# Sums of the heads' projection weights: made per step on VectorE, or once on GpSimd and kept in DRAM

**Profiler page.** How to read it: one execution, slowest core, us unless ns; L and a number is a source line. 1 busy time by engine, 2 the same in 40 slices (tenths; PEclk the granted TensorE clock), 3 DMA queues, 4 the chain that set the end, 5 groups by cost and what they waited for, 6 DMA issues and landing times. The chain is left out here.

```text
span 981.0 us, 14021 instructions
## 1 busy us (share of the span) xinstructions
PE 869.5 (89%) x4848; PEld 716.1 (73%) x4848; DVE 718.3 (73%) x1008; ACT 427.7 (44%) x1078; POOL 378.6 (39%) x264
## 2 busy tenths in 40 slices
PE   4688989886999998999978999999695989999977
PEld 4576767654788886888757888888584878787755
DVE  6878888885654457444448888888878978888856
ACT  3689898883333342333333333333341333333220
POOL 1345354453200000000316556566743556555243
PEclk9799999997999999999979999999798999999989
DMA  7000000000132333333112222222022122222002
GB/s 271 23 23 1 23 0 0 1 1 1 63 119 94 99 91 102 113 112 96 53 65 91 107 84 107 106 108 106 41 108 108 42 106 105 109 106 110 2 11 86
DMA packets 19863, 73.49 MB, mean 75 GB/s; under 512 B 3824, under 2 KB 3824, under 8 KB 15856
## 3 DMA queue, kind: packets, MB, share of 16 engines
q1 hardware_dynamic: 19824, 72.99, 20.6%
HBM read 70.88 MB, written 2.10 MB: 74 GB/s over the span
## 5 line engine op out<-in xcount | busy, mean ns | idle before, releaser
L376 POOL TENSOR_TENSOR a_p<-a_p,a_rinv 128x1024 f32<-128x1024 f32 x64 | 94.7, 1501 | 124.3 <-DVE a_rinv L545 124.3
L145 POOL TENSOR_TENSOR a_wq0l<-a_q_raw,a_wq0h 128x768 fp32r<-128x768 f32 x32 | 62.6, 1974 | 167.3 <-ACT a_wq0h L140 167.3
L416 ACT ACTIVATE a_p<-a_sc,a_nmax 128x256 f32<-128x256 f32 (+1 forms) x256 | 112.9, 449 | 16.7 <-DVE a_nmax L539 15.6
L145 POOL TENSOR_TENSOR a_wq1l<-a_q_raw,a_wq1h 128x768 fp32r<-128x768 f32 x32 | 63.4, 2006 | 90.0 <-ACT a_wq1h L140 90.0
L973 DVE SCALAR_TENSOR_TENSOR f_gated<-f_th,f_ps_g 128x512 f32<-128x512 f32 x28 | 19.2, 687 | 98.2 <-ACT f_th L899 98.2
L1278 DVE TENSOR_TENSOR early<-a_ps_p,early 128x1536 f32<-128x1536 f32 (+2 forms) x48 | 58.5, 1220 | 18.9 <-PE a_ps_p L222 17.2
L899 ACT ACTIVATE f_th<-f_ps_g 128x512 f32<-128x512 f32 x28 | 16.7, 597 | 120.3 <-PE f_ps_u L222 120.3
L1324 DVE TENSOR_TENSOR a_wsum<-a_wsum,a_p_raw 128x512 f32<-128x512 f32 x32 | 62.3, 1948 | 1.1
L702 PE MATMUL a_ps_t<-ident,a_p 128*128 128x128 f32 x384 | 56.5, 285 | 3.4 <-ACT a_pt_k L441 3.4
L1285 DVE TENSOR_REDUCE a_sc<-early 128x12 f32<-128x1536 f32 (+2 forms) x48 | 58.1, 1211 | 0.6
L702 PEld LDWEIGHTS a_ps_t<-ident,a_p 128*128 128x128 f32 x384 | 44.6, 145 | 15.4 <-issue 9.9
(11 more groups left out here) (327 smaller groups left out, 2890.0 us busy)
## 6 DMA issues: line engine op xcount, KB each, us to landing
a_q_raw<-wqkv SPq DMA_DIRECT2D x15, 1536.0 KB, 7.7
a_p_raw<-wproj SPq DMA_DIRECT2D x16, 1024.0 KB, 4.8
gu_raw<-ffn SPq DMA_DIRECT2D x28, 512.0 KB, 4.1
early<-ffn SPq DMA_DIRECT2D x28, 256.0 KB, 2.6
a_xs<-hidden SPq DMA_DIRECT2D x4, 512.0 KB, 3.9
x<-hidden SPq DMA_DIRECT2D x1, 2048.0 KB, 13.3
out<-l_y SPq DMA_DIRECT2D x8, 256.0 KB, 2.2
a_q_raw<-wqkv SPq DMA_DIRECT2D x4, 384.0 KB, 3.4
```

The lines of the kernel that those rows point to most:

```text
L145: self.nc.gpsimd.tensor_tensor(self.wq2[e][1][:, kc, :], self.q_raw[:, kc, :], self.wq2[e][0][:, kc, :].bitcast(F32), ALU.subtract).then_i ...
L376: nc.gpsimd.tensor_tensor(p[:, c % 2, :, :], p[:, c % 2, :, :], spread(rinv[:, c % 2, t, :], 2, p.shape[-1]), ALU.mult).then_inc(done, 1)
L416: last = nc.scalar.activation(p[:, c % 2, j, :], s[:, c % 2, j, :], ACT.Exp, bias=nmax[:, c % 2, j:j + 1], accum_out=rsum[:, c % 2, t, j:j ...
```

**Timings so far.**

| What | Value |
|---|---|
| Time, median of 3 runs | 979.13 us |
| Profiled execution: its time, and its span | 982.71 us, 981.0 us |
| Busy over the span: TensorE, VectorE, ScalarE, GpSimd | 869.5, 718.3, 427.7, 378.6 us |
| Feed-forward, 300 to 350 us: TensorE, VectorE, GpSimd busy | 50.00, 23.96, 0.00 of 50 us |
| First half's steps, 600 to 650 us: TensorE, VectorE, GpSimd busy | 49.97, 43.91, 30.47 of 50 us |
| Half boundary, 750 to 800 us: TensorE, VectorE, GpSimd busy | 35.65, 41.71, 26.50 of 50 us |
| Second half's steps, 850 to 900 us: TensorE, VectorE, GpSimd busy | 47.00, 43.48, 30.28 of 50 us |
| VectorE's adds of the weight sums: first of a step (16), the others (32) | median 954 ns, mean 1948 ns |

**Reference program.**

```python
q = qkv[:, :, :, :Q_PER_GROUP, :].reshape(S, B, NUM_HEADS, HEAD_DIM)
k = qkv[:, :, :, Q_PER_GROUP, :]
v = qkv[:, :, :, Q_PER_GROUP + 1, :]
...
scores = jnp.einsum('bhsd,bhtd->bhst', q, k) * scale
causal = jnp.tril(jnp.ones((S, S), dtype=bool))
scores = jnp.where(causal, scores, jnp.finfo(scores.dtype).min)
attn = jax.nn.softmax(scores, axis=-1)
out = jnp.einsum('bhst,bhtd->bhsd', attn, v)
out = out.transpose(2, 0, 1, 3).reshape(S, B, NUM_HEADS * HEAD_DIM)
return jnp.einsum('sbe,he->sbh', out, weight_proj)
```

**Patch.** The three adds of each group run on GpSimd during the feed-forward, once for all 16 steps: it loads a group's four blocks into p_raw, adds them, and stores the sum to a scratch in DRAM. In the second attention p_raw is five blocks wide, and the fifth is loaded from the scratch by a transfer of its own.

```diff
-        self.q_raw, self.p_raw = sb("q_raw", [P, KC, QKV]), sb("p_raw", [P, QG, D])
+        self.q_raw, self.p_raw = sb("q_raw", [P, KC, QKV]), sb("p_raw", [P, QG + 1, D])
+        self.sums = nc.dram_tensor("a1_weight_sums", (G1, P, D), F32, kind="Internal").ap()
...
-            sp.dma_start(gw.p_raw[:], wproj[0]).then_inc(gw.p_in, 16)
+            sp.wait_ge(sum_out, 16 * G1)
+            sp.dma_start(gw.p_raw[:, 0:QG, :], wproj[0]).then_inc(gw.p_in, 16)
+            sp.dma_start(gw.p_raw[:, QG, :], gw.sums[0]).then_inc(gw.p_in, 16)
...
+            def weight_sums():
+                for g in range(G1):
+                    raw, out = gw.p_raw, wsum[:, g % 2, :]
+                    if g >= 1:
+                        pool.wait_ge(sum_sb, 3 * g)
+                    pool.dma_start(raw[:, 0:QG, :], wproj[g]).then_inc(sum_in, 16)
+                    pool.wait_ge(sum_in, 16 * g + 16)
+                    if g >= 2:
+                        pool.wait_ge(sum_out, 16 * (g - 1))
+                    nc.gpsimd.tensor_tensor(out, raw[:, 0, :], raw[:, 1, :], ALU.add).then_inc(sum_sb, 1)
+                    for j in range(2, QG):
+                        pool.wait_ge(sum_sb, 3 * g + j - 1)
+                        nc.gpsimd.tensor_tensor(out, out, raw[:, j, :], ALU.add).then_inc(sum_sb, 1)
+                    pool.wait_ge(sum_sb, 3 * g + 3)
+                    pool.dma_start(gw.sums[g], out).then_inc(sum_out, 16)
...
+            weight_sums()
             for half in range(2):
                 for i in range(T // 2):
                     power(2 * half + i + 2, pair_tmp["ve"], pair_tmp["rstd"], 2)
...
                     sp.wait_ge(wp_lo, PROJ * n)
-                    sp.dma_start(p_raw[:], wproj[g]).then_inc(p_in, 16)
+                    sp.dma_start(p_raw[:, 0:QG, :], wproj[g]).then_inc(p_in, 16)
+                    sp.dma_start(p_raw[:, QG, :], gw.sums[g]).then_inc(p_in, 16)
...
                 if j == 0:
-                    act.wait_ge(p_in, 16 * n + 16)
-                if j == QG:
-                    act.wait_ge(wsum_sb, 3 * n + 3)
-                raw = p_raw[:, j, :] if j < QG else wsum[:]
-                nc.scalar.activation(wp2[e][0][:, j, :], raw, ACT.Copy).then_inc(wp_hi, 1)
+                    act.wait_ge(p_in, 32 * n + 32)
+                nc.scalar.activation(wp2[e][0][:, j, :], p_raw[:, j, :], ACT.Copy).then_inc(wp_hi, 1)
...
-            def weight_sum(n):
-                dve.wait_ge(p_in, 16 * n + 16)
-                if not (isinstance(n, int) and n == 0):
-                    dve.wait_ge(wp_lo, PROJ * n)
-                nc.vector.tensor_tensor(wsum[:], p_raw[:, 0, :], p_raw[:, 1, :], ALU.add).then_inc(wsum_sb, 1)
-                for j in range(2, QG):
-                    dve.wait_ge(wsum_sb, 3 * n + j - 1)
-                    nc.vector.tensor_tensor(wsum[:], wsum[:], p_raw[:, j, :], ALU.add).then_inc(wsum_sb, 1)
...
                     sums(n, i)
-                    if i == 0:
-                        weight_sum(n)
```

More of the change, by code:

```diff
@@ L817, in feed_forward0 @@
         d2 = [[sb(f"d{e}{i}", [P, D], F32R) for i in "hl"] for e in range(2)]
+        wsum = sb("wsum", [P, 2, D])
         th, gated, h = sb("th", [P, T * P]), sb("gated", [P, T * P]), sb("h", [P, T * P])
@@ L831, in feed_forward0 @@
         w_ps, w_sb = sem("w_ps"), sem("w_sb")
+        sum_in, sum_sb, sum_out = sem("sum_in"), sem("sum_sb"), sem("sum_out")
         dve_own = sem("dve_own")
@@ L1087, in attention1 @@
         q_raw, p_raw, wq2 = gw.q_raw, gw.p_raw, gw.wq2
-        wsum = sb("wsum", [P, D])
         wp2 = [[sb(f"wp{e}{i}", [P, PROJ, D], F32R) for i in "hl"] for e in range(2)]
@@ L1107, in attention1 @@
         zt_ps, zt_hi, zt_lo, dt_ps, dt_hi, dt_lo = (sem(n) for n in ("zt_ps", "zt_hi", "zt_lo", "dt_ps", "dt_hi", "dt_lo"))
-        d_sb, wsum_sb = sem("d_sb"), sem("wsum_sb")
+        d_sb = sem("d_sb")
         v0_hi, v0_lo, v0_kept = sem("v0_hi"), sem("v0_lo"), sem("v0_kept")
@@ L1148, in p_low @@
                 pool.wait_ge(wp_hi, PROJ * n + j + 1)
-                raw = p_raw[:, j, :] if j < QG else wsum[:]
-                nc.gpsimd.tensor_tensor(wp2[e][1][:, j, :], raw, wp2[e][0][:, j, :].bitcast(F32),
+                nc.gpsimd.tensor_tensor(wp2[e][1][:, j, :], p_raw[:, j, :], wp2[e][0][:, j, :].bitcast(F32),
                                         ALU.subtract).then_inc(wp_lo, 1)
```

**Outcome.** The changed kernel took 1009.37 us (median of 4 runs, 1006.02 to 1011.33) beside 979.08 us for the kernel before (median of 4 runs): a ratio of 1.03, 95% interval 1.0267 to 1.0333, so 3% slower. The profiled execution took 1008.84 us, with a span of 1007.1 us, 26.1 us more than the profiled span before (the medians lie 30 us apart).

What follows compares the result with a forecast made beforehand. It took the ring of loads, rounding and GpSimd's subtractions to set second-half steps, with TensorE as long in the first half; 979 - 16 (edges) + 6 (ring) + 2 (feed-forward) = 971 us, 8 times in 10 between 962 and 979.

Steps and rivals of the forecast that it cites:

- a ring that sets the step: Second half: weight loads, ScalarE's rounding and GpSimd's subtractions set the step, 24.4 us, 9.55 of it GpSimd idle behind the load.
- GpSimd gets back some 0.6 us: Attention steps: GpSimd's pair of subtractions beside VectorE's adds took 4.27 us, the pair before 3.63; some 0.6 us returns.
- The transfer's price: Between p_raw and q_raw, a third transfer of 256 KB takes about 1.3 us more at q_raw's rate.
- where TensorE is as long as the ring: First half: ring growth counts only half of the +0.7 us set for each of six second-half steps; 6 us back together.
- the 16 us at the edges: Where VectorE's chain is alone (step 0, end of first half, step 8, last step), removing the adds gains about 16 us.
- step 0: First attention step: TensorE waits 4.49 us for the product behind the sum, counted as gain.
- the end of the first half: Half boundary: a TensorE wait of 4.64 us, counted as gain where VectorE's chain is alone.
- The wait of 12.08 us: Step 8: its late end and the norm behind make TensorE wait 12.08 us, perhaps 4.5 by the sum.
- the last step: End of the attention: two of the adds take 2.38 us, worth about 2 us.
- The feed-forward: Eight groups of loads, adds and stores need roughly 90 of 115 us in its first half; slowing VectorE may cost 2 us.
- The way to the other side that was named: Load issues and extra bytes add 1.5 us to the ring in 14 steps, 21 us: 984 us; slower had chance 0.12.

**Why the prediction was wrong.**

It forecast 971 us, 8 faster; the kernel became 30 us slower. The main cause: with VectorE's adds gone, its products of softmax weights and values ran beside GpSimd's last five subtractions of a step, where both engines read SBUF and hold each other up, and these subtractions belong to the ring that sets the step. Of the 34 us between the forecast and the profiled difference of 26, some 20 lie in the steady steps and 15 at the edges.

What it got right: the loads of weights, ScalarE's rounding and GpSimd's subtractions form a ring that sets the step, and a third transfer between p_raw (the raw weights of the projection) and q_raw (those of the next queries) lengthens it. Issuing the load of q_raw ahead of that of p_raw, which opens this ring, brought the changed kernel from 1009.4 to 966.9 us, with the collision and the third transfer left in.

**The step that failed: "GpSimd gets back some 0.6 us".** It counted the one collision that the adds had with GpSimd's subtractions of wq and took it away; that part came true (4.27 us became 3.68). It did not ask what VectorE would do in the time set free. The adds had kept the value products, which read two operands from SBUF, behind GpSimd's last five subtractions. Without them the products start some 5 us earlier in the step, on top of those five, which then take 8.8 us instead of 6.85. In sum GpSimd lost 1.4 us in a step instead of gaining 0.6. With only the adds removed, from all steps but the first, and nothing added, the kernel took 992.1 us beside 981.2, and a step grew by 1.4 to 1.5 us; with useless adds put back into the changed kernel it fell from 1009.4 to 995.4 us. This collision, inside the ring, is the larger part of what a step lost, 1.4 to 1.5 of 2.6 us.

**The transfer's price was somewhat too high, and its reach too small.** The forecast was 1.3 us in a step; the transfer alone cost 0.8 to 0.9 us and brought the kernel before from 981.2 to 993.5 us. The ring's growth was halved for the first half of the steps, "where TensorE is as long as the ring". The reading was near the mark, the halving was not: there most steps took 24.4 to 24.6 us in the kernel before, and TensorE alone needs 24.3 (as with the ring opened), so nearly all growth of the ring counted. It was forecast as 0.7 us in six steps and half of that in the others; it was about 2.6 us in each of ten.

**Most of the 16 us at the edges did not come.** Removing the adds does shorten VectorE's chain, but at three of the four edges little or nothing came of it. In step 0 TensorE's wait of 4.49 us for VectorE went away (0.79 us for GpSimd was left), and the next load of q_raw left only 0.5 us earlier after the first: GpSimd began its part of that step at 518.0 us (517.8 before) and was done with it at 533.1 (532.6). At the end of the first half the wait for VectorE fell from 4.64 to 1.68 us, but TensorE then waited 7.28 us for GpSimd (0.36 before), whose subtractions of x overlap more of the value products (6.64 us for three, 5.28 before). The wait of 12.08 us in the first step of the second half, of which 4.5 had been put down to the sum, still took 11.21, and the whole boundary grew by 3.0 us. Only the last step paid, 3.9 us, where 2 had been set down. With the ring open the change was worth nothing that could be measured: 966.9 us with it and 966.0 without it, each 0.985 of its kernel before.

**The feed-forward cost about what was set down.** The sums take from 271.8 to 370.7 us, 99 us where 90 were estimated, and are done 0.3 us after the first norm wanted GpSimd; the attention starts 1.5 us later, where 2 had been set down. That is less than the 3.4 us by which this point differs among four kernels that make no sums there, so the agreement may be luck.

The way to the other side that was named, a ring longer by 1.5 us in 14 steps, named the right ring and one cause of two: the transfer made 0.8 to 0.9 us of the 2.6 in ten steps, the collision the larger part, and most of the gain was gone as well.

**What to carry to other kernels.**

Before taking work off an engine that is not the limit, ask what it does in the time set free and whom that meets: here the removed adds were a delay that kept two SBUF readers apart. Follow the ring that sets the step through every queue, and look for the wait in it that is only an order of issue: putting one load ahead of another took the kernel before from 981.4 to 966.0 us, and with that order the change cost nothing measurable. An idle wait at an edge is a gain only as far as the next wait behind it allows.

**What the runs showed of the hardware.**

The collision draws out both sides. Five GpSimd subtractions of 128x512 took 6.8 us when VectorE's products of two SBUF tensors came behind them and 8.8 beside three such products, which themselves took 6.7 us instead of 3.5. The instructions of the two engines took turns: a subtraction of 1.3 us that started while a product was running took 2.8, and a product of 1.8 us that started while a subtraction was running took 2.8. A 1 MB load issued by GpSimd landed after 6.2 us, the same load issued by SyncE after 4.8, in another stage and beside other transfers, so that difference is not settled here.
